# Four GNN and four expert layers: norms over three engines, gate weights held still, shares in PSUM, X additions moved to VectorE

### Which function is being tuned?

```python
x = x + gcn(_layernorm(x), ...)            # 3 x (matmul, gather 50000 edges, segment sum)
x = x + moe_relu(_layernorm(x), ...)       # top 2 of 16 experts, then a second norm with gamma, beta
x = x + attention(_layernorm(x), ...)      # scores per edge, softmax per target, weighted sum
x = x + moe_top_one(_layernorm(x), ...)    # top 1 of 8 experts
x = x + weighted_graph(_layernorm(x), ...) # matmul, gather, weighted segment sum
x = x + moe_graph_gate(_layernorm(x), ...) # 2 experts for all rows, then a second norm with gamma, beta
x = x + sage(_layernorm(x), ...)           # 3 x (gather, mean, two matmuls, batch norm)
x = x + deep_experts(_layernorm(x), ...)   # 8 experts, gates by softmax
```

### Which lines change?

The norms are written out without loops; a plain norm gives the last 11 of its 25 tiles to ScalarE, and a turned norm has TensorE transpose T through four banks and ScalarE copy them out. The closing norms (add_normed) work in chunks of 5 tiles, with the scaling on ScalarE, and beta is added to X earlier, at the start of the expert stage's VectorE program. The gate stages hold the gate's weights in TensorE and stream 512 rows of X past them; ScalarE adds the bias, TensorE turns the small result. In attend the shares are also copied into two PSUM banks, from which VectorE reads them, and the products use 6 banks in place of 8. What GpSimd added to X during attention's projection is added by VectorE in two passes within the two foldings of weights before it. The output projection of attention moves into a function of its own, with the same steps.

```diff
@@ layernorm @@
+    pair = c.stat_pair[:, :].rearrange("p (g n) -> p g n", n=2)
...
-                ch = Chain(v, s["vec"], row_stats(c, v, stats, agg, lambda g: c.rows(c.X, g), 0))
+                for i in range(parts):
+                    for g in range(i * CH, (i + 1) * CH):
+                        last = nc.vector.bn_stats(stats[:, g * 6:(g + 1) * 6], x3[:, g, :])
+                    last.then_inc(s["rows_ready"].sem, 1)
+                for i in range(parts):
+                    v.wait_ge(s["rows_ready"].sem, s["rows_ready"].at(i + 1))
+                    for g in range(i * CH, (i + 1) * CH):
+                        last = nc.vector.bn_aggr(pair[:, g, :], stats[:, g * 6:(g + 1) * 6])
+                last.then_inc(s["rows_ready"].sem, 1)
+                v.wait_ge(s["rows_ready"].sem, s["rows_ready"].at(parts + 1))
+                ch = Chain(v, s["vec"])
                 ch.link(nc.vector.tensor_scalar(c.rstd[:, :], pair[:, :, 1], eps, None, ALU.add))
                 v.sem_inc(s["stats_ready"].sem, 1)
                 v.wait_ge(s["act"].sem, s["act"].at(1))
                 ch.link(nc.vector.reciprocal(c.rstd[:, :], c.rstd[:, :]))
                 if not turn:
-                    with v.Fori(0, G) as g:
-                        nc.vector.tensor_scalar(c.rows(c.T, g), c.rows(c.X, g), c.mean[:, bass.ds(g, 1)],
...
+                    ch.link(nc.vector.scalar_tensor_tensor(shift[:, :], pair[:, :, 0], -1.0, c.rstd[:, :], ALU.mult, ALU.mult))
+                    v.sem_inc(s["stats_ready"].sem, 1)
+                for g in range(mine):
+                    nc.vector.tensor_scalar(t3[:, g, :], x3[:, g, :], pair[:, g, 0:1], c.rstd[:, g:g + 1], ALU.subtract, ALU.mult)\
+                        .then_inc(s["summed"].sem, 1)
...
+                    for g in range(G):
+                        act.wait_ge(s["turned"].sem, s["turned"].at(g + 1))
+                        nc.scalar.activation(b3[:, :, g * P:(g + 1) * P], c.bank[g % 4][:, 0:D].rearrange("p (k n) -> p k n", k=KD),
+                                             ACT.Copy).then_inc(s["turned_out"].sem, 1)
+                else:
+                    act.wait_ge(s["stats_ready"].sem, s["stats_ready"].at(2))
+                    for g in range(mine, G):
+                        nc.scalar.activation(t3[:, g, :], x3[:, g, :], ACT.Identity, scale=c.rstd[:, g:g + 1],
+                                             bias=shift[:, g:g + 1]).then_inc(s["outcome"].sem, 1)
+
...
+            if turn:
+                @block.tensor
+                def _(pe):
...
+                    for g in range(G):
+                        pe.wait_ge(s["summed"].sem, s["summed"].at(g + 1))
+                        pe.wait_ge(s["turned_out"].sem, s["turned_out"].at(max(g - 3, 0)))
                         for k in range(KD):
-                            last = nc.tensor.transpose(c.bank[b][:, k * P:(k + 1) * P],
+                            last = nc.tensor.transpose(c.bank[g % 4][:, k * P:(k + 1) * P], t3[:, g, k * P:(k + 1) * P], c.ident[:, :])
...
@@ project @@
-            if aside is not None:
-                @block.gpsimd
-                def _(pool):
-                    aside(pool)
-
...
@@ gate_logits @@
-                        nc.tensor.matmul(o, ring[:, b * D + k * P:b * D + (k + 1) * P], w[:, k * width:(k + 1) * width],
-                                         start=(k == 0), stop=False)
-                    nc.tensor.matmul(o, c.ones[0:1, :], row[:, :], start=False, stop=True).then_inc(s["product"].sem, 1)
-                per_tile(pe, multiply, lambda g, b: None)
+                        last = nc.tensor.matmul(c.bank[i % 2][0:width, 0:n], w[:, k * width:(k + 1) * width],
+                                                xt[:, k, i * wide:i * wide + n], start=(k == 0), stop=(k == KD - 1))
+                    last.then_inc(s["product"].sem, 1)
+                multiply(0)
+                for i in range(chunks):
+                    multiply(i + 1)
+                    pe.wait_ge(s["turned_out"].sem, s["turned_out"].at(i + 1))
+                    pe.wait_ge(s["product_out"].sem, s["product_out"].at(max(i - 1, 0)))
+                    for t in range(tiles(i)):
+                        last = nc.tensor.matmul(c.bank[2 + i % 2][:, t * width:(t + 1) * width],
+                                                across[:, i % 2 * wide + t * P:i % 2 * wide + (t + 1) * P],
+                                                c.ident[0:width, 0:width], start=True, stop=True)
+                    last.then_inc(s["turned"].sem, 1)
...
+                for i in range(chunks):
+                    act.wait_ge(s["product"].sem, s["product"].at(i + 1))
+                    act.wait_ge(s["turned"].sem, s["turned"].at(max(i - 1, 0)))
+                    n = tiles(i) * P
+                    nc.scalar.activation(across[:, i % 2 * wide:i % 2 * wide + n], c.bank[i % 2][0:width, 0:n], ACT.Identity,
+                                         bias=column[:, :]).then_inc(s["turned_out"].sem, 1)
...
+                for i in range(chunks):
+                    v.wait_ge(s["turned"].sem, s["turned"].at(i + 1))
+                    n = tiles(i) * width
+                    nc.vector.tensor_copy(logits[:, i * at_once * width:i * at_once * width + n], c.bank[2 + i % 2][:, 0:n])\
+                        .then_inc(s["product_out"].sem, 1)
...
@@ experts, routed: first in the body of VectorE @@
                 nc.vector.memset(c.ACC[:, :], 0.0).then_inc(s["vec"].sem, 1)
+                if before is not None:
+                    before(v)
                 v.wait_ge(s["vec"].sem, s["vec"].at(1))
...
@@ add_normed @@
+def shifted(c, row):
+
+    def before(v):
+        x3 = c.X[:, :].rearrange("p (g d) -> p g d", d=D)
+        c.nc.vector.tensor_tensor(x3, x3, row[:, :].unsqueeze(1).broadcast_to([P, G, D]), ALU.add).then_inc(c.s["cleared"].sem, 1)
+    return before
...
+                def add(i):
+                    if i < chunks:
+                        nc.vector.tensor_tensor(part(t3, i), part(t3, i), part(a3, i), ALU.add).then_inc(s["summed"].sem, 1)
+                add(0)
+                for i in range(chunks):
+                    add(i + 1)
+                    v.wait_ge(s["summed"].sem, s["summed"].at(i + 1))
...
+                def scaled(i):
+                    if i < chunks:
+                        v.wait_ge(s["outcome"].sem, s["outcome"].at(i + 1))
+                        nc.vector.tensor_tensor(part(t3, i), part(t3, i), wide(gamma, CH), ALU.mult).then_inc(s["product"].sem, 1)
+                scaled(0)
+                for i in range(chunks):
+                    scaled(i + 1)
+                    v.wait_ge(s["product"].sem, s["product"].at(i + 1))
+                    nc.vector.tensor_tensor(part(x3, i), part(x3, i), part(t3, i), ALU.add).then_inc(s["product_out"].sem, 1)
...
+                for g in range(G):
+                    last = nc.scalar.activation(t3[:, g, :], t3[:, g, :], ACT.Identity, scale=c.rstd[:, g:g + 1],
+                                                bias=shift[:, g:g + 1])
+                    if g % CH == CH - 1:
+                        last.then_inc(s["outcome"].sem, 1)
...
@@ attend @@
+        beside = [c.bank[6 + h][:, 0:HALF * HEADS].rearrange("p (t e) -> p t e", e=HEADS) for h in range(2)]
...
-                        pe.wait_ge(s["summed"].sem, s["summed"].at(k * HALF + j - HALF + 1))
-                        nc.tensor.matmul(c.bank[j][:, 0:AW], hot[:, q * P:(q + 1) * P], rows[:, q * LINE:q * LINE + AW],
+                        before = j - 5 if j >= 6 else j - 1 if j < 2 else j - 7
+                        pe.wait_ge(s["summed"].sem, s["summed"].at(k * HALF + before))
+                        nc.tensor.matmul(c.bank[j % 6][:, 0:AW], hot[:, q * P:(q + 1) * P], rows[:, q * LINE:q * LINE + AW],
...
-                    nc.scalar.activation(w3[:, h * HALF:(h + 1) * HALF, D:AW],
-                                         shares[:, bass.ds(k * (HALF * HEADS), HALF * HEADS)].rearrange("p (t e) -> p t e", e=HEADS),
-                                         ACT.Copy).then_inc(s["exps_ready"].sem, 1)
+                    part = shares[:, bass.ds(k * (HALF * HEADS), HALF * HEADS)].rearrange("p (t e) -> p t e", e=HEADS)
+                    nc.scalar.activation(w3[:, h * HALF:(h + 1) * HALF, D:AW], part, ACT.Copy)
+                    nc.scalar.activation(beside[h], part, ACT.Copy).then_inc(s["exps_ready"].sem, 1)
...
-                            w3[:, q, D:AW].unsqueeze(2).broadcast_to([P, HEADS, DK]), ALU.mult).then_inc(s["score_ready"].sem, 1)
+                            beside[h][:, j, :].unsqueeze(2).broadcast_to([P, HEADS, DK]), ALU.mult).then_inc(s["score_ready"].sem, 1)
...
@@ fold @@
                 nc.vector.memset(r[:, :], 0.0).then_inc(s["vec"].sem, 1)
+                beside().then_inc(s["cleared"].sem, 1)
                 v.wait_ge(s["loaded"].sem, s["loaded"].at(16 * n_loads))
...
@@ attention @@
```

(162 more changed lines are left out.)

127 lines of the change are left out of this document (30 added, 97 removed).

### What does the profiler show before the change?

One profiled execution on the slowest core, in us unless ns is written; L12 is line 12 of the kernel. 1 busy time (PEld: TensorE's weight loads), 2 busy tenths in 40 slices (PEclk: granted clock), 3 DMA queues, 4 the chain that ended last, 5 costly groups with the idle time before them and its releaser, 6 DMA issues. The chain is left out here.

```text
span 9043.9 us, 117804 instructions
## 1 busy us (share of the span) xinstructions
PE 6316.5 (70%) x20434; PEld 3812.6 (42%) x20435; DVE 4105.7 (45%) x11458; ACT 1212.9 (13%) x3476; POOL 4622.5 (51%) x4697
## 2 busy tenths in 40 slices
PE   4715878978638436745557958864887887787798
PEld 4712333333226324433336743333334334334576
DVE  6563444454520256676651035544543543543333
ACT  2200000000002102210012320011001001001233
POOL 2774767767537316747746017710772772772000
PEclk9998656555559768867776975567657667667799
DMA  0002343343327503323321533310332332331000
GB/s 28 2 2 68 105 106 103 104 105 105 80 97 226 161 27 98 104 64 91 91 48 36 156 98 105 104 34 20 105 105 48 104 105 47 106 104 35 13 13 23
DMA packets 427316, 718.02 MB, mean 79 GB/s; under 512 B 131359, under 2 KB 277874, under 8 KB 427186
## 3 DMA queue, kind: packets, MB, share of 16 engines
q0 software_dynamic: 211936, 512.30, 21.0%
q1 hardware_dynamic: 215250, 204.22, 7.4%
HBM read 643.62 MB, written 72.57 MB: 79 GB/s over the span
## 5 line engine op out<-in xcount | busy, mean ns | idle before, releaser
L849 PE MATMUL bank<-ag_rows,ag_hot 128*128 128x256 f32 x5824 | 3117.1, 650 | 831.0 <-DVE ag_hot L869 348.8
L849 PEld LDWEIGHTS bank<-ag_rows,ag_hot 128*128 128x128 f32 x5824 | 1361.4, 287 | 2585.0 <-issue 1059.1
L805 POOL DMA_INDIRECT ag_rows<-sage_table,ag_idx x1248 | 1183.9, 949 | 1103.5 <-ACT ag_idx L790 739.8
L805 POOL DMA_INDIRECT ag_rows<-gcn_table,ag_idx x1248 | 1184.1, 949 | 536.8 <-issue 371.2
L879 DVE TENSOR_TENSOR ACC<-ACC,bank 128x256 f32 x1456 | 609.4, 419 | 1333.0 <-PE bank L849 1178.2
L879 DVE TENSOR_TENSOR ODD<-ODD,bank 128x256 f32 x1456 | 607.8, 417 | 534.8 <-PE bank L849 533.6
L805 POOL DMA_INDIRECT at_rows<-v_table,at_idx x416 | 468.0, 1125 | 200.3 <-issue 117.6
L200 POOL DMA_INDIRECT rec_dram_dst<-out_rec,slot x391 | 425.1, 1087 | 279.6 <-DVE slot L405 160.7
L869 DVE TENSOR_SCALAR ag_hot<-iota,rec_dst 128x128 f32<-128x128 f32 x2496 | 524.0, 297 | 38.7 <-issue 37.4
L790 ACT ACTIVATE ag_idx<-rec_dst 128x4 int32 (+1 forms) x624 | 127.9, 208 | 3011.4 <-PE bank L849 2904.5
L805 POOL DMA_INDIRECT es_rows<-k_table,es_idx x416 | 395.9, 952 | 235.1 <-ACT es_idx L790 117.8
(11 more groups left out here) (431 smaller groups left out, 7939.1 us busy)
## 6 DMA issues: line engine op xcount, KB each, us to landing
rt_w<-in_L_ffn_w SPq DMA_DIRECT2D x132, 512.0 KB
rt_w<-in_L_ffn_Wd SPq DMA_DIRECT2D x36, 1024.0 KB
ag_rows<-gcn_table,ag_idx POOLq DMA_INDIRECT x1248
ag_rows<-sage_table,ag_idx POOLq DMA_INDIRECT x1248
rt_x<-L_sent SPq DMA_DIRECT2D x102, 128.0 KB
L_returned<-rt_out SPq DMA_DIRECT2D x102, 128.0 KB
sage_table<-T SPq DMA_DIRECT2D x3, 3200.0 KB
L_sent<-zeros SPq DMA_DIRECT2D x1, 8448.0 KB
```

The costliest lines, as they stand in the source:

```text
L805: nc.gpsimd.indirect_dma_start(rows[:, j * stride:j * stride + D], None, table[:, :], bass.IndirectOffsetOnAxis(ap=idx_ring[:, j:j + 1], a ...
L849: nc.tensor.matmul(c.bank[j][:, 0:D], hot[:, q * P:(q + 1) * P], rows[:, q * D:(q + 1) * D], start=True, stop=True).then_inc(s["product"]. ...
```

### How fast was the old version?

| | before |
|---|---|
| time, median of 3 (lowest to highest) | 9049.83 us (9045.71 to 9049.96) |
| time of the profiled execution | 9045.67 us |
| its span | 9043.9 us |
| granted TensorE clock, mean | 0.725 |
| busy: TensorE matmul | 6316.5 us (70%) |
| busy: GpSimd | 4622.5 us (51%) |
| busy: VectorE | 4105.7 us (45%) |
| busy: ScalarE | 1212.9 us (13%) |

### Faster or slower?

The edit saved 3.7% of the run time.

The kernel takes 8713.26 us, median of 4 runs (8705.41 to 8726.49), against 9049.9 us; the ratio is 0.963, 95% interval 0.9613 to 0.9647. That is 337 us less. The profiled execution after took 8726.49 us, the longest of the four; its span is 8724.8 us, 319.1 us less than the span before.

The account below looks back on a forecast made before the run. Most of the span was put in edge stages left alone, with GpSimd setting attend's pace. Savings of 60, 27, 44, 45, 30 and 50 us summed to about 256 us, giving 8795 us, range 8725 to 8880.

Parts of the forecast that it names:

- Turned norms: Four turned norms: VectorE's PSUM copies, 40.5 us, and 15.1 us of waiting go to ScalarE; 45 us less in all.
- the transposes as the bound: In the turned norms, once ScalarE copies out of PSUM, TensorE's transposes bound, so 45 us are gained in all.
- Attend: Attend stage: with shares in PSUM, gathers fall from 1125 to 952 ns; about 525 us instead of 586, 60 less.
- Projection of attention: Attention projection: without GpSimd 24 VectorE copies lose some 30 us; passes inside the foldings cost about 3; net 27 us.
- Plain norms: Four plain norms: VectorE hands 11 of 25 tiles to ScalarE, loses loop waits and copies; about 11 us each, 44 in all.
- Gate stages: Two gate stages: lose most of each tile's product wait, about 23 us each, but pay for wide products; 30 us together.
- closing norms: Two closing norms: scaling goes to ScalarE, beta pass into expert stages where VectorE waits anyway; 25 us each, 50 together.
- The six product banks: Feared in attend: TensorE waits for VectorE's sums, the 60 us gain is lost and 52 half rounds grow by 2 us.
- The fear of 4% more in the aggregations: Busier norms lower TensorE's granted clock, so aggregations, some 3900 us, take 4% longer; with attend's slowdown about 9115 us; slower 0.02.

### Why was the prediction right in its direction and wrong in its size?

The time was forecast at 8795 us, 8725 to 8880, and came out at 8713 us. Each stage named became shorter; the sum was too small by 87 us in the profiled stages (343 against 256), and the turned norms alone make 46 of these.

The main cause of the measured outcome is that six kinds of stages between and beside the aggregations became shorter, 343 us by the two traces. The largest part is what the eight norms gained when they were written out without loops, with the fewer waits and small copies that went with it: the norms became 147 us shorter, and 93 us of that remained when the work that ScalarE took over and the added banks were undone. Attend became 71 us shorter, nearly all because VectorE no longer stretches GpSimd's gathers; the gate stages and closing norms 91 us; four PSUM banks together with ScalarE's copies made 41.5 us in the turned norms, ScalarE's share 12 us in the plain ones, and the projection of attention without GpSimd's passes 35 us. The seven aggregations and the score stage kept their length within 0.6%.

**Turned norms, 91 us against 45: the step that failed.** The forecast moved VectorE's copies out of PSUM and the wait before them, 55.6 us in all, to ScalarE, and let TensorE's transposes bound what was left, so 45 us. It named no duration for a transpose. In the trace before, their records last 422 ns in the median:

```profile
L602 PE MATMUL bank<-ident,ln_ring x200: 369/422/476, 2485.1 to 8411.4; 128*128 128x128 f32 x100
```

That is not their pace. These are the transposes of one turned norm in the changed kernel, in two stretches (start and end, length in us, busy time and count of the transposes and of their weight loads, granted clock, DMA):

```profile
2473.80:2478.70 4.90, 4.90 (x23) 4.87 (x24) 0.50 0.00 0
2478.70:2482.50 3.80, 3.79 (x29) 2.72 (x27) 1.00 0.00 0
```

With the granted clock still at 0.50, as in the whole loop before, 23 transposes took 4.90 us, 0.21 us each, while each record still lasts 421 ns: back to back, the records overlap. So the step that failed is the transposes as the bound: they held the norm back only in that stretch, and at half of what a record lasts. There TensorE did bound the norm, at 0.43 us for a tile against 0.33 us of VectorE's scaling. At the full level 29 transposes took 3.80 us, 0.13 us each or 0.26 us for a tile, less than VectorE's scaling. In all, 50 transposes took 8.2 to 8.7 us, beside a VectorE that scales 25 tiles in 8.2 us and a ScalarE that copies them in 7.9 to 8.5 us, and the loop fell from about 26 to 9.1 to 9.7 us in a norm.

The rest of the miss is what the term did not contain. With VectorE made to copy again, the four norms grew by 27.4 us; with two PSUM banks in place of four, by 26.5 us; with both, by 41.5 us. So to the code with neither, more banks alone bring 14 us, ScalarE's copies alone 15 us, and both together 41.5 us. The remaining 50 of the 91 us came with the code without loops, half of it in the statistics (16.2 to 10.0 us a norm) and half in the scaling and turning.

**Attend, 71 us against 60: right in mechanism, a little small.** The forecast named the VectorE multiply with both operands in SBUF as what stretched GpSimd's gathers from 952 to 1125 ns. With the shares read from SBUF again and all else left as changed, the gathers lasted 1121 ns and the stage 612.9 us, against 952 ns and 545.7 us. By the kernels' medians this step is worth 52 us, by the two traces 67 us. The size was off because the forecast added 11 us of waits to its sum of 514 us, and the weighings took 515 us: the waits behind the late gathers went too, 74.3 us of VectorE's waiting for gathered rows before and 8.3 us after. The page "SBUF — State Buffer" of the Trainium skill, section "Who interferes with whom", says that a VectorE instruction with two SBUF inputs contends with a GpSimd instruction that reads SBUF. The traces agree: 1121 to 1125 ns with two SBUF inputs, 952 ns with one of them in PSUM. That GpSimd's index read is what collides was not measured here.

**Projection of attention, 34 us against 27.** The forecast was that VectorE's copies lose what GpSimd's passes cost them, and that the passes on VectorE nearly hide in the foldings. They hide entirely, where the forecast set 3 us aside: the foldings took 24.4 us before, 25.0 us after, and 25.0 us again with the passes taken back out. With GpSimd's passes put back the projection took 151.9 us in place of 117.3 us, and single copies 16.5 and over 7 us in place of 0.28 us. The same section of the Trainium skill's page "SBUF — State Buffer" says of VectorE in a 2-port mode, which a copy can enter, that whichever of the two engines issues first holds the shared ports for the whole instruction and the other stands. The copies that end with GpSimd's passes of 13.7 and 16.6 us agree; in which mode they ran no row tells.

**Plain norms, 55 us against 44, and the reason was half right.** The forecast gave the gain to ScalarE's share of the tiles and to the lost loop together. With all 25 tiles back on VectorE only 11.7 us returned; 43.5 us came with the straight-line code, by difference. In the loop five tiles of statistics took 3.3 us, 16.2 us for 25; written out they take 10.0 us.

**Gate stages, 39 us against 30, closing norms, 52 us against 50.** The forecast was near for both. The gates now need 2.81 us for 4 tiles, 0.70 us for each, against 1.50 us before; the wide products cost less than was set aside. These two were read from the traces alone; no run isolated them. The closing norms are shorter in part because beta is added earlier, and that pass meets GpSimd in the first expert stage:

```profile
2638.15 6.83 DVE L1726 TENSOR_TENSOR X<-X,beta 128x6400 f32<-128x6400 f32 x1 [58.73 <-PEq L1357]
2638.76 7.04 POOL L200 DMA_INDIRECT rec_dram_src<-out_rec,slot  x1 [6.76 <-POOLq L1357]
```

The pass reads X and beta from SBUF, and the indirect DMA that GpSimd issued beside it took 7.04 us; the next ones take 0.96 us, and before the change none of these 391 took over 1.01 us. So the change brings back once the collision that it removes in attend. Whether it costs time isn't shown: routing and this expert stage together took 500.3 us in the one trace before and 504.2 to 512.3 us in the seven traces that have the pass there.

**What was feared.** The six product banks did not slow attend: with them the stage takes 545.7 us. The fear of 4% more in the aggregations, put at some 3900 us (they take 3762 us before), did not come true: their mean granted clock is 0.59 before and 0.58 after, they took 3775 us in the profiled execution after, and the kernel in which only the plain norms were changed back shows them at 537.3 to 538.3 us each, as before the change.

### What carries over to other kernels?

A duration read in a stage that waits between its instructions is not the pace of that engine: look for the same form back to back, and at the granted clock beside it, before calling it the next bound. Where GpSimd issues gathers beside a VectorE instruction with both operands in SBUF, try one operand in PSUM, and keep GpSimd's own passes away from VectorE's SBUF copies. A short stage of many small tiles can gain from straight-line code, more buffers and a second engine together: in the turned norms the first brought 50 us, the other two 14 and 15 us each alone and 41.5 us together.

### What did the runs show of the hardware?

With the shares in SBUF, a gather of attend was stretched not by one weighing of 0.42 us but by a run of them: 3.19 us beside 7 weighings in a row, against 0.95 us for its neighbours. Before the change the longest took 3.41 us, 45 of the 416 took over 1.2 us, and the median was 946 ns, so the mean of 1125 ns hid a few long ones. One long VectorE pass did the same: an indirect DMA beside a pass of 6.83 us with both operands in SBUF took 7.04 us in place of 0.96 us.

ScalarE took 0.50 us for a tile of 128x256 scaled and shifted by columns; its copies of the same size out of PSUM started 0.27 us apart once TensorE ran at the full level. VectorE scaled such a tile in 0.33 us. A 128x128 float32 transpose has a record of 421 ns at a granted clock of 0.50, yet back to back they start 0.21 us apart at that clock. In the changed kernel's turned norms the granted clock was 0.72 to 0.80 on average over a loop of 9.1 to 9.7 us. With VectorE copying, or with two banks, TensorE had gaps, and it was 0.50 in five of the eight loops and 0.57 to 0.60 in the other three; all eight took 15.8 to 16.4 us.
